# K's float16 high part moved from VectorE to ScalarE, with low weight halves moved forward in VectorE's order

## Chip, cores and metric

The kernel runs on the 8 NeuronCores of one Trainium2 chip, each with its own 2 of the 16 batch items and no exchange between cores. The metric is the device time in microseconds of the slowest core.

## The reference

An audio tower of three blocks, in float32, over x of 16 x 64 x 2048:

```python
h = conv1d(x, conv_in_w, pad=3)                       # 64 -> 128 channels, 7 taps
h = gelu(groupnorm1(h, gn1_w, gn1_b))
h = conv1d(h, dw_w, stride=2, pad=2, groups=H) + dw_b # 5 taps, 2048 -> 1024
h = gelu(groupnorm1(conv1d(h, pw_w), gn2_w, gn2_b))   # 128 tokens of 1024 for each item
n = layernorm(h)
q, k, v = n @ Wq, n @ Wk, n @ Wv                      # 16 heads of 64
q, k = rotary(q), rotary(k)
h = h + softmax(causal(q @ k.T) / 8) @ v @ Wo
n = layernorm(h)
gate = softmax over the 16 best of 64 experts of (n @ Wq_w.T @ keys.T)
h = h + (gate * (n @ A_w.T)) @ B_w.T * 2
```

## The kernel before

Each core holds its two items (B = 2) as 2 x 128 tokens. Nearly every float32 product is done as three float16 products: each operand is split in a high part (the value rounded to float16, with a power of two as scale for weights) and a low part (what is left), and TensorE adds high x high, low x high and high x low in PSUM (`products`, L743). For weights and for most activations ScalarE makes the high part and VectorE the low one, in one instruction that reads the float32 value and the high part.

Weights come as 20 pieces of 128 x 2048 float32 (1 MB each) through a ring of eight `raw` buffers that SyncE fills: four of V, eight of K and Q, four of Wo, two of A, two of B. ScalarE squares every piece (`square`, L457), since its scale hangs on the sum of squares, and later writes the high part (`kq_weight` L476, `o_weight` L490, `a_weight` L496). VectorE makes the low part in halves of 1024 columns: `weight_half(step, half)`, L1369. Steps 0 to 7 are the K/Q pieces, K and Q in turn for each of four quads of heads; steps 8 to 11 are Wo's. The second half of a K/Q step signals `kq_low`, for which TensorE's product with that piece waits (L863) and SyncE's load into the freed slot (L376). A's halves are `a_half(i, half)` (L1384), made as `kq` tiles, as A and B take over the buffers of K and Q.

Attention goes over four quads n (QUADS) of four heads, as two pairs of heads j each:

- TensorE, `project_qk(n, which)` (L863): K (which = 0) or Q (which = 1) of the quad for 256 tokens, 48 matmuls of 256 columns, even half, then odd half. Other work is put between its steps by a table of places (L1035 to L1052): the quad's scores `score(n)` (L884), the transposes of probabilities `transpose_p(j)` (L909) and their products with V, `weigh_v(j)` (L917). The odd half waits until VectorE has read the odd half before (`summed`).
- ScalarE: `e_part` (L558) copies the even half to SBUF, `exps(j)` (L546) makes eight exponentials of 128 columns for two heads and items, `pt_part(j)` and `o_part(j)` make high parts of the transposed probabilities and of the output of a pair.
- VectorE: `qk_part(n, which)` (L1403) adds and subtracts even and odd half (L1412, L1413) into `sums`, multiplies by the rotary table (L1416), rounds to the high part `qk_hi` (a cast, L1421) and subtracts for the low part `qk_lo`. `maxima(j)` (L1425) reads the scores' maxima, `invert(j)` (L1434) the sums of exponentials, `pt_part(j)` (L1440) and `o_part(j)` (L1445) make low parts.
- GpSimd: `divide(j)` (L427) scales the pair's probabilities, 128 x 512 float32 from SBUF to SBUF; later it does the roots of the layer norms (L420).

All engines run lists that are written out by hand; an instruction behind a waiting one waits too. VectorE's list for attention is at L1563 to L1632, ScalarE's at L644 to L701.

After attention `project_out` (L934) multiplies by Wo, and VectorE adds to the residual (`residual`, L1449), takes moments (`token_moments`), waits for GpSimd's root and writes the normalized tokens `xn` (`layer_norm`, L1258), item 0 ahead of item 1. TensorE transposes them (L815), ScalarE and VectorE split them (`xt_part`). `score_experts(b)` (L1076) makes the router's scores and `expand(b)` (L1087) the product with A; that of item 0 takes its first four steps, waits for A's second low half (`aw_low` of 2), takes two more, makes item 1's transposes, and ends. `choose` and `gate_z` then gate it, and the product with B ends the kernel.

Of the kernel before, what the change touches and what calls it, by code (L numbers as in the profile page):

```python
# [91 lines left out]
def audio_tower_kernel(nc, x, token_w, pointwise_w, par, w_all, router, const, out):  # L92
# [4 lines left out]
    def sb(name, shape, dt, stack=whole):  # L97
        return stack.enter_context(nc.sbuf_tensor(name, shape, dt))

    def sem(name):  # L100
        return whole.enter_context(nc.semaphore(name))
# [82 lines left out]
    sums = sb("sums", [P, 2, GT], F32, attention_only)  # L184
    qk_hi = sb("qk_hi", [P, 2, 2, GT], F16, attention_only)
# [135 lines left out]
    rotated = sem("rotated")  # L321
    qk_high = sem("qk_high")
    qk_low = sem("qk_low")
    scores = sem("scores")
# [36 lines left out]
    def kq_part(n, which, part):  # L361
        at = (2 * which + part) * PIECE
        return kq[n % 2][:, at:at + PIECE]

    with whole, attention_only, nc.Block("audio_tower") as block:
# [76 lines left out]
        def _(act):  # L442
            def copy(dst, src, **kw):
                return act.activation(dst, src, ACT.Copy, **kw)  # L444
# [24 lines left out]
            def high(dst, piece, scale_col, signal):  # L469
                copy(dst, raw[piece % RING][:, :], scale=scl[:, scale_col:scale_col + 1]).then_inc(signal, 1)  # L470
# [5 lines left out]
            def kq_weight(n, which):  # L476
                act.wait_ge(kq_scaled, n + 1)
                if n == 0:

                    act.wait_ge(conv_done, B * NBLK)  # L480
                elif n == 1:

                    act.wait_ge(dw_done, 2 * B)
                else:

                    act.wait_ge(qk_made, 2 * (n - 2) + which + 1)
                col = KQ_ + 2 * n + which
                high(kq_part(n, which, 0), KQ_PIECES[2 * n + which], col, kq_high)
# [57 lines left out]
            def exps(j):  # L546
                act.wait_ge(bias_made, j + 1)
                if j > 1:

                    act.wait_ge(divided, j - 1)  # L550
                for hh in range(2):
                    for b in range(B):
                        c = hh * B + b
                        act.activation(prob[j % 2][:, c, :], s_ps[:, 2 * (j % 2) + hh, b * P:(b + 1) * P],  # L554
                                       ACT.Exp, bias=nb[j % 2][:, c:c + 1], scale=u_exp[j // 2],
                                       accum_out=rsum[j % 2][:, c:c + 1]).then_inc(exp_made, 1)

            def e_part(n, which):  # L558

                i = 2 * n + which  # L560
                act.wait_ge(e_made, i + 1)
                if i > 0:

                    act.wait_ge(summed, i)
                copy(even[:, :], qk_ps[0][:, which * GT:(which + 1) * GT]).then_inc(e_copied, 1)

            def pt_part(j):
                act.wait_ge(pt_made, j + 1)
                if j >= 2:
                    act.wait_ge(o_made, j - 1)  # L570
                copy(pt_hi[j % 2][:, :, :].rearrange("p a t -> p (a t)"), t_ps).then_inc(pt_high, 1)
# [73 lines left out]
            e_part(0, 0)  # L645
            square(10)
            kq_weight(1, 1)
            e_part(0, 1)
            square(11)

# [3 lines left out]
            e_part(1, 0)  # L654
            exps(0)
            exps(1)
            pt_part(0)
            e_part(1, 1)
            kq_weight(2, 1)
# [7 lines left out]
            square(15)  # L667
            exps(2)
            exps(3)
            pt_part(2)  # L670
            e_part(2, 1)
            kq_weight(3, 1)
# [7 lines left out]
            o_part(3)  # L680
            exps(4)
            exps(5)
            pt_part(4)
            e_part(3, 1)
            o_weight(1)
# [486 lines left out]
        def _(dve):  # L1172
# [131 lines left out]
            def low(dst, src, scale_col, hi):  # L1304
                return dve.scalar_tensor_tensor(out=dst, in0=src, scalar=scl[:, scale_col:scale_col + 1], in1=hi,  # L1305
                                                op0=ALU.mult, op1=ALU.subtract)
# [20 lines left out]
            def router_weight():  # L1327
                chain.link(scale_of(G_, G_ + 1))
                chain.link(dve.tensor_scalar(out=gr_hi[:, :], in0=g32[:, :], scalar1=scl[:, G_:G_ + 1],
                                             scalar2=None, op0=ALU.mult))  # L1330
                low(gr_lo[:, :], g32[:, :], G_, gr_hi[:, :]).then_inc(router_split, 1)
# [37 lines left out]
            def weight_half(step, half):  # L1369

                if step < len(KQ_PIECES):
                    kq_weight(step // 2, step % 2, (half,))
                else:
                    o_weight(step - len(KQ_PIECES), half)
# [9 lines left out]
            def a_half(i, half):  # L1384
                ab_half(a_hi, a_lo, A_PIECES, A_, aw_high, aw_low, i, half)
# [5 lines left out]
            def xt_part(t, f):  # L1391
                dve.wait_ge(xt_high, 2 * t + f + 1)
                b = t % B
                at = (slice(None), slice(f * 4, f * 4 + 4), slice(b * P, (b + 1) * P))
                subtract(xt_lo[at], bank(token_bank[b][f]).rearrange("p (k t) -> p k t", k=4),
                         xt_hi[at]).then_inc(xt_low, 1)
# [6 lines left out]
            def qk_part(n, which):  # L1403

                i = 2 * n + which
                dve.wait_ge(qk_made, i + 1)
                if i > 0:

                    dve.wait_ge(qk_low, i)
                dve.wait_ge(e_copied, i + 1)  # L1410
                odd = qk_ps[1][:, which * GT:(which + 1) * GT]
                dve.tensor_tensor(out=sums[:, 0, :], in0=even[:, :], in1=odd, op=ALU.add)  # L1412
                dve.tensor_tensor(out=sums[:, 1, :], in0=even[:, :], in1=odd, op=ALU.subtract).then_inc(summed, 1)  # L1413
                dve.wait_ge(summed, i + 1)
                both = sums[:, :, :].rearrange("p sd (b t) -> p sd b t", b=B)
                dve.tensor_tensor(out=both, in0=both, in1=rot.unsqueeze(2).to_broadcast([P, 2, B, P]),  # L1416
                                  op=ALU.mult).then_inc(rotated, 1)
                dve.wait_ge(rotated, i + 1)
                if n > 0:
                    dve.wait_ge(scores, n)  # L1420
                dve.tensor_copy(qk_hi[:, :, which, :], sums[:, :, :]).then_inc(qk_high, 1)  # L1421
                dve.wait_ge(qk_high, i + 1)
                subtract(qk_lo[:, :, which, :], sums[:, :, :], qk_hi[:, :, which, :]).then_inc(qk_low, 1)

# [9 lines left out]
            def invert(j):  # L1434
                dve.wait_ge(exp_made, (j + 1) * NH)
                if j > 1:
                    dve.wait_ge(divided, j - 1)
                dve.reciprocal(rinv[j % 2][:, :], rsum[j % 2][:, :]).then_inc(inverted, 1)  # L1438

            def pt_part(j):  # L1440
                dve.wait_ge(pt_high, j + 1)
                subtract(pt_lo[j % 2][:, :, :].rearrange("p a t -> p (a t)"), t_ps,
                         pt_hi[j % 2][:, :, :].rearrange("p a t -> p (a t)")).then_inc(pt_low, 1)

            def o_part(j):  # L1445
                dve.wait_ge(o_high, j + 1)
                subtract(o_lo[:, j, :], o_ps[:, 0:GT], o_hi[:, j, :]).then_inc(o_low, 1)
# [33 lines left out]
            for odd in range(2):  # L1481
                n = 4 - odd
# [80 lines left out]
            kq_weight(1, 0)  # L1563
            qk_part(0, 0)
            weight_half(3, 0)

            qk_part(0, 1)
            kq_scale(2, 2)
# [4 lines left out]
            invert(0)  # L1573
            qk_part(1, 0)
            invert(1)
            pt_part(0)
            weight_half(4, 1)
            o_part(0)
            pt_part(1)

            qk_part(1, 1)
            weight_half(5, 0)
            o_part(1)
            maxima(2)
            maxima(3)
            weight_half(5, 1)
            invert(2)
            qk_part(2, 0)
            invert(3)
            pt_part(2)  # L1590
            weight_half(6, 0)
            o_part(2)
            weight_half(6, 1)
            pt_part(3)
            one_scale(O_, o_total, o_totalled, o_scaled, V_, u_vo, 1.0)

            qk_part(2, 1)
            weight_half(7, 0)
            weight_half(7, 1)
            maxima(4)  # L1600
            maxima(5)
# [2 lines left out]
            invert(4)  # L1604
            qk_part(3, 0)
            invert(5)
            pt_part(4)
            weight_half(8, 1)
            weight_half(9, 0)
            o_part(4)  # L1610
            pt_part(5)

            qk_part(3, 1)
            weight_half(9, 1)
            o_part(5)
            maxima(6)
# [6 lines left out]
            pt_part(6)  # L1623
            one_scale(A_, a_total, a_totalled, a_scaled, None, None, None)
            o_part(6)
            weight_half(11, 1)
            pt_part(7)
            a_half(0, 0)
            o_part(7)
            a_half(0, 1)  # L1630
# [3 lines left out]
            a_half(1, 0)  # L1634
            layer_norm(B)
            router_weight()
            xt_part(B, 0)
            xt_part(B, 1)
            one_scale(B_, b_total, b_totalled, b_scaled, A_, u_ab, SCALING)
            residual(1, 0)  # L1640
            residual(1, 1)
            token_moments(B + 1)
            a_half(1, 1)

            def choose(b):

# [105 lines left out]
```

## Time and profile before

| what | value |
|---|---|
| runs shown | 191.79 and 205.22 us, median 198.5 us |
| profiled execution | 191.88 us |
| its span, slowest core (7) | 190.1 us |
| spans of cores 0 to 7 | 187.7, 188.3, 188.9, 188.8, 189.2, 187.7, 189.5, 190.1 us |
| mean granted clock, cores 0 to 7 | 1.000, 0.990, 0.991, 0.991, 0.991, 1.000, 0.991, 0.991 |
| TensorE matmuls busy | 174.5 us (92%) |
| VectorE busy | 157.5 us (83%) |
| ScalarE busy | 133.9 us (70%) |
| GpSimd busy | 18.3 us (10%) |

The span reaches from a core's first to its last instruction; the execution's time is that of the slowest core with what lies around it. Busy time is an average over stages with different limits: convolution (to about 48 us), V and layer norm (to 71), attention (to 149), output projection, router and experts (to the end). Times in the rows are microseconds from the start of the span of the core that is named; PE is TensorE, DVE VectorE, ACT ScalarE, POOL GpSimd.

### The profile page before, as it was taken

To read this page: it belongs to the slowest core of one execution; us is meant where nothing else is said; L and a number is where in the kernel's file an instruction comes from. 1 tells how busy PE (TensorE), PEld (TensorE's weight loads), DVE (VectorE), ACT (ScalarE), POOL (GpSimd) and SP (SyncE) were. 2 spreads that over 40 slices of the span, in tenths; PEclk is the share of its full clock that TensorE was granted. 3 is DMA by queue.
4 is the path that set the end of the run, shared out by engine and by line. 5 is a ranking of instruction groups with operands and counts; after the bars stand their busy time and mean duration, and the time that the engine had idled before them with its cause. 6 is when DMAs were issued, how large, how long until landed. Compare 5 with 4: busy or idle time off the path is not lost.

```text
span 190.1 us, 3444 instructions; the slowest of 8 cores (187.7 to 190.1 us)
## 1 busy us (share of the span) xinstructions
PE 174.5 (92%) x1319; PEld 116.5 (61%) x1319; DVE 157.5 (83%) x333; ACT 133.9 (70%) x201; POOL 18.3 (10%) x30
## 2 busy tenths in 40 slices
PE   7699999999999999999999878988998999499994
PEld 2487687876544448887787766863544455165453
DVE  2598797679788997899998788999988988878952
ACT  4599495989888969999999699489457934431100
POOL 1000101031120000000300300040060030300000
PEclk9999999999999999999999999999999999879999
DMA  4499995000499699560514326140000000000032
GB/s 92 106 269 339 352 317 222 0 0 2 143 269 305 214 360 276 205 221 3 221 34 191 114 110 222 40 184 3 0 0 0 3 2 0 0 3 0 0 110 110
DMA packets 4831, 23.97 MB, mean 126 GB/s; under 512 B 768, under 2 KB 1408, under 8 KB 2256
## 3 DMA queue, kind: packets, MB, share of 16 engines
q1 hardware_dynamic: 4656, 23.54, 37.6%
q10 hardware_dynamic: 160, 0.23, 0.9%
q8 instruction: 10, 0.16, 0.3%
q14 instruction: 5, 0.04, 0.1%
HBM read 22.72 MB, written 1.05 MB: 125 GB/s over the span
## 4 chain that ended last, share of the span: by engine, by line
PE 45%; DVE 33%; ACT 11%; issue 5%; DMA 3%; POOL 1%; ACTq 0%; DVEq 0%
PE banks L745 18%; DVE kq L1305 7%; PE banks L843 4%; PE banks L850 4%; DMA xn<-token_w 3%; ACT kq L444 3%; PE banks L859 3%; ACT pair L444 3%; PE banks L771 3%; DVE mx L1428 2%; DVE vo_lo L1305 2%; ACT square_out L466 2%; DVE sums L1416 2%; PE banks L781 2%; DVE h_res L1453 2%
## 5 line engine op out<-in xcount | busy, mean ns | idle before, releaser
L745 PE MATMUL banks<-xt_hi,kq 128*128 128x256 f16 x256 | 45.2, 273 | 2.1 <-DVE kq L1305 2.0
L466 ACT ACTIVATE square_out<-raw 128x2048 bf16<-128x2048 f32 x20 | 38.2, 1911 | 0.8 <-DMA raw<-w_all 0.3
L745 PE MATMUL banks<-xt_lo,kq 128*128 128x256 f16 x128 | 34.9, 272 | 0.0
L1305 DVE SCALAR_TENSOR_TENSOR kq<-raw,scl,kq 128x1024 f16<-128x1024 f32 x24 | 30.7, 1296 | 2.1 <-ACT kq L444 1.8
L745 PEld LDWEIGHTS banks<-xt_hi,kq 128*128 128x128 f16 x256 | 25.3, 99 | 6.9 <-DVE kq L1305 2.6
L444 ACT ACTIVATE kq<-raw,scl 128x2048 f16<-128x2048 f32 x12 | 23.9, 1999 | 3.0 <-DVEq L1361 3.0
L1305 DVE SCALAR_TENSOR_TENSOR vo_lo<-raw,scl,vo_hi 128x1024 f16<-128x1024 f32 (+1 forms) x14 | 20.5, 1474 | 0.0
L554 ACT ACTIVATE prob<-banks,nb,unscale 128x128 f32<-128x128 f32 x32 | 14.2, 464 | 4.8 <-DVE nb L1431 4.8
L771 PE MATMUL banks<-split,cwh_dup 128*128 128x512 f32 (+1 forms) x63 | 15.3, 379 | 1.6 <-ACT cwh_dup L444 1.5
L432 POOL TENSOR_TENSOR pn<-prob,rinv 128x512 f32<-128x512 f32 x8 | 9.3, 1159 | 75.7 <-DVE rinv L1438 72.4
L444 ACT ACTIVATE vo_hi<-raw,scl 128x2048 f16<-128x2048 f32 x8 | 15.8, 1996 | 0.0
L424 POOL TENSOR_TENSOR rstd<-var,half_neg 128x1 f32<-128x1 f32 x8 | 8.2, 1027 | 70.3 <-DVE var L1203 43.7
L771 PEld LDWEIGHTS banks<-split,cwh_dup 128*128 128x128 f32 x63 | 11.0, 188 | 4.4 <-ACT cwh_dup L444 1.7
L745 PE MATMUL banks<-vo_hi,o_hi 128*128 128x512 f16 x32 | 12.2, 380 | 1.3 <-DVE sums L1413 0.9
L745 PEld LDWEIGHTS banks<-xt_lo,kq 128*128 128x128 f16 x128 | 12.5, 98 | 1.3
L745 PE MATMUL banks<-kq,xt_hi 128*128 128x512 f16 x32 | 10.1, 398 | 2.6 <-DVE kq L1305 2.6
L745 PE MATMUL banks<-vo_lo,o_hi 128*128 128x512 f16 x32 | 12.1, 379 | 0.0
L745 PE MATMUL banks<-vo_hi,o_lo 128*128 128x512 f16 x32 | 12.1, 379 | 0.0
L444 ACT ACTIVATE xt_hi<-banks 128x512 f16<-128x512 f32 x8 | 4.5, 595 | 8.5 <-PE banks L824 8.5
L444 ACT ACTIVATE pair<-xs 64x512 fp32r<-64x512 f32 (+7 forms) x14 | 9.3, 687 | 0.2
L781 PE MATMUL banks<-pair,cwl_pair 128*128 128x512 f32 x32 | 8.6, 396 | 0.0
L444 ACT ACTIVATE pt_hi<-banks 128x512 f16<-128x512 f32 x8 | 4.8, 600 | 4.5 <-PE banks L914 4.5
(175 smaller groups left out, 353.4 us busy)
## 6 DMA issues: line engine op xcount, KB each, us to landing
raw<-w_all SPq DMA_DIRECT2D x20, 1024.0 KB, 8.0
out<-raw SPq DMA_DIRECT2D x3, 256.0 KB, 2.5
cst<-const SPq DMA_DIRECT2D x1, 320.0 KB, 6.3
xs<-x SPq DMA_DIRECT2D x1, 259.2 KB, 5.6
xs<-x SPq DMA_DIRECT2D x2, 128.0 KB, 5.0
out<-raw SPq DMA_DIRECT2D x2, 128.0 KB, 1.8
xs<-x SPq DMA_DIRECT2D x1, 252.8 KB, 6.4
xn<-token_w ACTq DMA_DIRECT2D x1, 128.0 KB, 5.4
```

What stands on the lines that cost most here:

```text
L424: pool.tensor_tensor(out=rstd[:, i:i + 1], in0=var[:, i:i + 1], in1=half_neg[:, :], op=ALU.pow).then_inc(root_made, 1)
L432: pool.tensor_tensor(out=pn[:, :, :], in0=prob[j % 2][:, :, :], in1=rinv[j % 2][:, :].unsqueeze(2).to_broadcast([P, NH, P]), op=ALU.mult). ...
L444: return act.activation(dst, src, ACT.Copy, **kw)
L466: act.activation(square_out[:, :], raw[piece % RING][:, :], ACT.Square, accum_out=sq[:, sq_col(piece):sq_col(piece) + 1]).then_inc(squared, 1)
L554: act.activation(prob[j % 2][:, c, :], s_ps[:, 2 * (j % 2) + hh, b * P:(b + 1) * P], ACT.Exp, bias=nb[j % 2][:, c:c + 1], scale=u_exp[j // 2],
L745: last = pe.matmul(o, l, r, start=first, stop=end)
L771: pe.matmul(dst, cwh_dup[:, k * H:(k + 1) * H], split[b][:, c0 + k:c1 + k], start=(k == 0 and c0 % BLK == 0), stop=False)
L781: last = pe.matmul(conv_ps[b][blk], cwl_pair[:, m * H:(m + 1) * H], pair[b][:, t0 + 2 * m:t0 + 2 * m + BLK], start=False, stop=(m == 3))
L843: pe.matmul(v_ps[b, f], xt_hi[:, k, tokens], vo_hi[:, c:c + BLK], start=k == 0, stop=False)
L850: pe.matmul(v_ps[b, f], xt_lo[:, k, tokens], vo_hi[:, c:c + BLK], start=False, stop=False)
L859: last = pe.matmul(v_ps[b, f], xt_hi[:, k, tokens], vo_lo[:, c:c + BLK], start=False, stop=k == KC - 1)
L1305: return dve.scalar_tensor_tensor(out=dst, in0=src, scalar=scl[:, scale_col:scale_col + 1], in1=hi, op0=ALU.mult, op1=ALU.subtract)
```

## The change

ScalarE gets `k_high(n)`, which rounds K's rotated sums to `qk_hi`; VectorE's `qk_part` does so for Q alone. The subtraction for K's low part becomes `split_qk(n, 0)`, called one item later in VectorE's list. In that list weight halves go forward: (4,1), (6,1) and (8,1) ahead of `pt_part` of an even pair, and (5,0), (5,1), (6,0) and (7,0) a place earlier; (9,0) goes behind `qk_part(3, 1)`, and `pt_part(7)` ahead of (11,1). `a_half(1, 1)` goes from behind the second item's moments to ahead of `xt_part(B, 0)`.

```diff
+            def k_high(n):
+
+                act.wait_ge(rotated, 2 * n + 1)
+                if n > 0:
+                    act.wait_ge(scores, n)
+                copy(qk_hi[:, :, 0, :], sums[:, :, :]).then_inc(qk_high, 1)
+
             def pt_part(j):
...
             kq_weight(1, 1)
+            k_high(0)
             e_part(0, 1)
...
             exps(0)
             exps(1)
+            k_high(1)
             pt_part(0)
...
             exps(2)
             exps(3)
+            k_high(2)
             pt_part(2)
...
             exps(4)
             exps(5)
+            k_high(3)
             pt_part(4)
...
                 dve.wait_ge(rotated, i + 1)
-                if n > 0:
-                    dve.wait_ge(scores, n)
-                dve.tensor_copy(qk_hi[:, :, which, :], sums[:, :, :]).then_inc(qk_high, 1)
+                if which == 1:
+                    if n > 0:
+                        dve.wait_ge(scores, n)
+                    dve.tensor_copy(qk_hi[:, :, which, :], sums[:, :, :]).then_inc(qk_high, 1)
+                    split_qk(n, which)
+
+            def split_qk(n, which):
+                i = 2 * n + which
                 dve.wait_ge(qk_high, i + 1)
                 subtract(qk_lo[:, :, which, :], sums[:, :, :], qk_hi[:, :, which, :]).then_inc(qk_low, 1)
...
             weight_half(3, 0)
+            split_qk(0, 0)
...
             qk_part(1, 0)
             invert(1)
+            weight_half(4, 1)
             pt_part(0)
-            weight_half(4, 1)
+            split_qk(1, 0)
+            weight_half(5, 0)
             o_part(0)
             pt_part(1)

             qk_part(1, 1)
-            weight_half(5, 0)
+            weight_half(5, 1)
             o_part(1)
             maxima(2)
             maxima(3)
-            weight_half(5, 1)
+            weight_half(6, 0)
             invert(2)
             qk_part(2, 0)
             invert(3)
+            weight_half(6, 1)
             pt_part(2)
-            weight_half(6, 0)
+            split_qk(2, 0)
             o_part(2)
-            weight_half(6, 1)
+            weight_half(7, 0)
             pt_part(3)
             one_scale(O_, o_total, o_totalled, o_scaled, V_, u_vo, 1.0)

             qk_part(2, 1)
-            weight_half(7, 0)
             weight_half(7, 1)
             maxima(4)
             maxima(5)
...
             qk_part(3, 0)
             invert(5)
+            weight_half(8, 1)
             pt_part(4)
-            weight_half(8, 1)
-            weight_half(9, 0)
+            split_qk(3, 0)
             o_part(4)
             pt_part(5)

             qk_part(3, 1)
+            weight_half(9, 0)
             weight_half(9, 1)
...
             o_part(6)
+            pt_part(7)
             weight_half(11, 1)
-            pt_part(7)
             a_half(0, 0)
...
             router_weight()
+            a_half(1, 1)
             xt_part(B, 0)
             xt_part(B, 1)
             one_scale(B_, b_total, b_totalled, b_scaled, A_, u_ab, SCALING)
             residual(1, 0)
             residual(1, 1)
             token_moments(B + 1)
-            a_half(1, 1)
```

## Rows read from the trace of the kernel before

**Rows 1.** Waits of PE, core 7: who waited for whom, total, times, longest.
```profile
PE banks L745 <- DVE kq L1305: 4.6, 3, 2.6
```

**Rows 2.** PE in order of time, core 7: start, us, instruction, [idle before <-releaser].
```profile
105.34 0.28 PE L745 MATMUL banks<-xt_hi,kq 128*128 128x256 f16 x1 [1.04 <-DVE kq L1305]
...
113.34 0.28 PE L745 MATMUL banks<-xt_hi,kq 128*128 128x256 f16 x1 [0.97 <-DVE kq L1305]
...
118.05 0.61 PE L896 MATMUL banks<-mask_bf,ident_bf 128*128 128x256 bf16 x4 [0.63 <-DVE qk_lo L1176]
```

**Rows 3.** PE in order of time, core 7, behind the last wait for A.
```profile
164.57 0.69 PE L745 MATMUL banks<-kq,xt_hi 128*128 128x512 f16 x2 [2.57 <-DVE kq L1305]
...
166.76 1.82 PE L824 MATMUL banks<-cst,xn 128*128 128x128 f32 x8
...
170.00 0.20 PE L745 MATMUL banks<-gr_hi,xt_hi 128*128 128x64 f16 x1
```

**Rows 4.** PE in order of time, core 5, the same stretch.
```profile
162.85 0.60 PE L745 MATMUL banks<-kq,xt_hi 128*128 128x512 f16 x2 [2.57 <-DVE kq L1305]
...
167.04 0.20 PE L745 MATMUL banks<-gr_hi,xt_hi 128*128 128x64 f16 x1 [0.55 <-DVE xt_lo L1176]
```

**Rows 5.** DVE in order of time, core 7, around K of the second quad.
```profile
91.25 0.17 DVE L1438 RECIPROCAL rinv<-rsum 128x4 f32<-128x4 f32 x1
...
92.12 0.97 DVE L1416 TENSOR_TENSOR sums<-sums,cst 128x512 f32<-128x512 f32 x1
93.12 0.43 DVE L1421 CAST qk_hi<-sums 128x512 f16<-128x512 f32 x1
93.58 0.69 DVE L1176 TENSOR_TENSOR qk_lo<-sums,qk_hi 128x512 f16<-128x512 f32 x1
...
94.85 1.71 DVE L1305 SCALAR_TENSOR_TENSOR kq<-raw,scl,kq 128x1024 f16<-128x1024 f32 x1
```

**Rows 6.** Groups of ACT by shape, core 7: busy us, mean ns, idle before.
```profile
L505 ACT ACTIVATE square_out<-g 128x512 bf16<-128x512 f32 x1 | 0.6, 629 | 0.1
```

**Rows 7.** ACT in order of time, core 7.
```profile
87.08 2.00 ACT L444 ACTIVATE kq<-raw,scl 128x2048 f16<-128x2048 f32 x1
...
89.32 0.46 ACT L554 ACTIVATE prob<-banks,nb,unscale 128x128 f32<-128x128 f32 x1
...
111.25 0.39 ACT L444 ACTIVATE o_hi<-banks 128x256 f16<-128x256 f32 x1
```

**Rows 8.** DVE in order of time, core 7, the later items of attention.
```profile
102.28 0.69 DVE L1428 TENSOR_REDUCE mx<-banks 128x4 f32<-128x512 f32 x1 [0.59 <-PE banks L751]
...
109.23 0.69 DVE L1176 TENSOR_TENSOR pt_lo<-banks,pt_hi 128x512 f16<-128x512 f32 x1 [0.92 <-ACT pt_hi L444]
...
111.67 0.42 DVE L1176 TENSOR_TENSOR o_lo<-banks,o_hi 128x256 f16<-128x256 f32 x1 [0.56 <-ACT o_hi L444]
...
117.91 2.47 DVE L1305 SCALAR_TENSOR_TENSOR kq<-raw,scl,kq 128x1024 f16<-128x1024 f32 x2
120.30 0.68 DVE L1428 TENSOR_REDUCE mx<-banks 128x4 f32<-128x512 f32 x1
...
135.06 0.69 DVE L1428 TENSOR_REDUCE mx<-banks 128x4 f32<-128x512 f32 x1
...
138.06 1.25 DVE L1305 SCALAR_TENSOR_TENSOR vo_lo<-raw,scl,vo_hi 128x1024 f16<-128x1024 f32 x1
```

**Rows 9.** POOL in order of time, core 7: the second and seventh division of probabilities.
```profile
94.44 1.04 POOL L432 TENSOR_TENSOR pn<-prob,rinv 128x512 f32<-128x512 f32 x1 [1.90 <-DVE rinv L1438]
...
138.22 1.99 POOL L432 TENSOR_TENSOR pn<-prob,rinv 128x512 f32<-128x512 f32 x1 [10.45 <-DVE rinv L1438]
```

**Rows 10.** DVE in order of time, core 7, ahead of the second router scores.
```profile
157.05 1.28 DVE L1176 TENSOR_TENSOR xt_lo<-banks,xt_hi 128x512 f16<-128x512 f32 x2
...
163.24 1.27 DVE L1305 SCALAR_TENSOR_TENSOR kq<-raw,scl,kq 128x1024 f16<-128x1024 f32 x1
164.95 1.00 DVE L1273 TENSOR_SCALAR xn<-h_res,ln_mv,rstd 128x512 f32<-128x512 f32 x2 [0.44 <-POOL rstd L424]
```

## The prediction

> **What bounds the kernel now.** I read the waits of TensorE first, since it is the busiest engine. One releaser leads: VectorE's low weight parts, 4.6 us in three waits [rows 1]. TensorE's order of time shows where they lie: 1.04 at 105.34, 0.97 at 113.34, then 0.63 at 118.05 for K/Q's low part [rows 2], and 2.57 at 164.57 for the second half of A's low part [rows 3]. Behind that one, matmuls run longer for a while: eight transposes take 1.82 us on core 7, and the second router scores start 5.43 us after the resumption, at 170.00 [rows 3]. On core 5, which waited the same 2.57 and whose granted clock stayed at 1.000, they start 4.19 after it, and VectorE holds them for the last 0.55 [rows 4]. So the fall of TensorE's clock to half (2.4 to 1.2 GHz) on core 7 cost 1.24 us there.
>
> Behind 170.0 TensorE runs nearly without a wait, so the kernel's time is the start of those scores plus 20.1 us of span. Two chains end there: TensorE through the first expansion, and VectorE through residuals, moments, the root on POOL, xn, choice and xt_lo. Ahead of that, in the attention stage, VectorE is the engine with work left over; ScalarE comes close.
>
> **The change, part by part.** I go from mark to mark in VectorE's order and ask how much earlier (-) or later (+) it stands there than now.
>
> *K's high part.* VectorE loses four casts of 0.46 (93.12 to 93.58 [rows 5]), 1.84 in all. ScalarE gains four copies of 128x512 from SBUF. None stands in the trace; the nearest row is the 128x512 square from SBUF, 0.63 [rows 6], which I take less the 0.13 by which an instruction there overlaps the next: 0.50 of ScalarE's time. The ends are 0.26 (a 256-column copy, 0.39 [rows 7], less the same) and 0.63.
>
> *To the first inversion, now at 91.25 [rows 5].* Here ScalarE has no slack: a weight runs from 87.08 to 89.08 and the exponentials follow at 89.32 [rows 7]. The extra copy, less 0.08 of a wait that it swallows, moves them by 0.42, and four exponentials later the inversion comes at 91.52; what VectorE saved on item 0 is idle time before it. **+0.27.**
>
> *To the third maxima, 102.28 [rows 8].* One half more is done by then, +1.20 (two take 2.39, from 117.91 to 120.30 [rows 8]). A cast goes, -0.46. Half (4,1), now ahead of the low probabilities, starts before POOL's division instead of 0.41 behind it and isn't stretched from 1.28 to 1.71: -0.43 [rows 5, 9]. POOL pays: a division takes 1.04, but 1.99 where such a half began 0.16 ahead of it [rows 8, 9], so the odd one ends near 95.65, and split_qk behind it is stretched by 0.27, as the multiplication is now at 92.12 (0.97 against 0.69 for the like subtraction at 93.58 [rows 5]). Half (5,0), a place earlier, finds ScalarE's high half 0.5 late: a wait of 0.56. Gone are the 0.59 for scores [rows 8] and two of 0.08. Sum: 1.20 - 0.46 - 0.43 + 0.27 + 0.56 - 0.75 = +0.39, and with the 0.27 the mark is **+0.66**, half (5,1) being done. TensorE's second score is as late, so its 1.04 goes but it arrives 0.65 later: 105.34 becomes 104.95.
>
> *To half (7,1), now in the pair at 117.91.* Three halves on either side. A cast goes (-0.46), and waits of 0.92, 0.56 [rows 8] and 0.24 go; new are 0.91 for the third pair's o_hi, which stands behind a 2.0 us weight on ScalarE (at 111.25 now [rows 7]), and 0.24 of stretched split. -1.03, which makes **-0.35** at the mark, 117.6. TensorE's 0.97 goes too, but its score at 118.05 needs this item's low part: it comes there early and waits until 117.7. Of the waits of 1.04, 0.97 and 0.63, 2.64 together, 0.35 is gained and the rest is one new wait.
>
> *To the last pair's maxima, 135.06.* One half fewer (-1.20: the maxima at 120.30 come near 119.1), and a cast less (-0.46). Back come 0.25 for scores, 0.83 for the fifth pair's o_hi, which half (9,0) no longer covers, 0.25 of stretched split and 0.06; 0.42 of stretch on (8,1) and (9,0) goes. That is -0.69; adding start times one by one gives -0.58, and I take the smaller: **-0.9** at the mark. Half of the casts' 1.84 arrives.
>
> *To the residuals.* The order is as now but for the last pair's low probabilities ahead of half (11,1). TensorE's wait for these goes, but the last output's low part is held by ScalarE's A weight on both sides: -0.87 stays.
>
> *The A half.* Now it starts at 163.24, while VectorE waits for POOL's root; xn starts at 164.95 whatever it does [rows 10]. Ahead of xt_lo (157.05) that cover is gone: +1.19 on the chain of xt_lo, residuals, variance, root and xn, against the 0.87 gained. xn's first tile is ready not at 165.47 but near 165.8. TensorE waits 0.8 for xt_lo, expands from 159.4 with 18 matmuls of 0.216 and is through at 163.3; then it waits 2.5 us for xn in place of 2.57 for the A half. **The stall changes its owner.** Where the clock doesn't fall the scores start at 169.1, 0.32 after now's 168.76 (164.57 + 4.19). Where it falls: four transposes 0.90, twice, to 167.6, and six matmuls at 0.22 to 0.43 each, 168.9 to 170.2; I take 170.0, as now.
>
> *Moved DMAs and queues.* Low K/Q halves free the slots of pieces 16 to 19; all four come earlier, and I find no wait for a load in the attention stage, so 0 (a late one would show as ScalarE waiting for raw). POOL's queue holds only divisions and roots, counted above.
>
> The sum: 0 on a core whose clock falls, and six of eight fell. The profiled execution took 191.88 (span 190.1 and 1.8 around it), so 191.9. Of the two runs shown, 191.79 lies beside it and 205.22 far off; their median of 198.5 is of neither, and I predict against the profiled one.
>
> **A rule weighed against the rows.** A half begun under a division lasts 1.71 for 1.28, a division begun under a half 1.99 for 1.04 [rows 5, 9]. By the Trainium skill, page "SBUF — State Buffer", section "Who interferes with whom", of a VectorE instruction with two SBUF inputs and a GpSimd one that reads SBUF, the one that starts second is blocked until the other has finished. The trace agrees: the half begun at 94.85 gains 0.43, what was left of the division less the half's own start. By that rule each of three odd divisions ends up to 0.9 late, as summed above; were both only slowed in proportion, -0.87 would be -0.75 and the time 0.1 more. The rule speaks against placing halves just behind the inversions.
>
> **The rivals.** *All named waits go.* If moving halves simply removed 1.04, 0.97, 0.63 and 2.57, and the clock's 1.24, the time would be 191.88 - 6.45 = 185.4. For it: these are TensorE's largest waits in those stages. Against: VectorE has the same halves to do, behind each wait stands its next product, and xn, which TensorE needs next, comes later by the A half's move. 6%.
> *VectorE's saving comes whole and the clock holds.* If ScalarE's copies hide, -1.84 comes in place of -0.87, and the scores start at 169.1 - 0.97: -1.87, 190.0. For it: two of eight cores kept their clock behind the same stall, and a third of the loss hangs on the unmeasured copy. Against: the slowest core decides. 22%.
> *The other side: ScalarE's copy holds the exponentials.* At 0.63 a copy that delays exponentials or pt_hi at every item, not the first alone, eats each cast it saves: -0.87 becomes +0.4, so 193.2; with one more fall of the clock, at the new gap before the third score, 194.4. It decides from the second item with a copy on ScalarE's path. For it: ahead of the first inversion ScalarE follows itself. Against: VectorE's new waits of 0.91 and 0.83 lie behind weights of 2.0 us, which a copy moves little. 15%.
> *The move doesn't take effect,* since split_qk's wait for ScalarE holds VectorE as the cast did: this costs under 0.3 and stays inside the forecast.
> My forecast, a stall that changes owner, 191.0 to 192.8, has the other 57%.
>
> **How the numbers follow.** The likeliest is 191.9. To hold 8 in 10 the range takes in the second rival and the third: 189.2 to 194.6; the first stays out. A measurement of this kernel tells about 2% from no change, that is 188.0 to 195.7. Faster by more: the first rival and a little of the second, 0.08. Slower by more: the third with two falls of the clock, 0.05. The rest is 0.87.
>
> **What would show it.** Right: four casts fewer on VectorE and four copies of about 0.6 on ScalarE; TensorE's waits at 105 and 113 gone, that for K/Q's low part not shorter than 0.6; its wait for the A half gone, with one of 2 to 2.7 us for xn in its place; three odd divisions near 2 us. Wrong: no long wait of TensorE for xn, or the last pair's maxima more than 1.8 earlier, or later, than now; then the sum over attention has failed.

## The result, and the profile after

| | before | after |
|---|---|---|
| median of the runs | 191.61 us | 190.44 us (189.24 to 190.91) |
| ratio, 95% interval | | 0.9942 [0.9926, 0.9959] |
| profiled execution, its span | 191.88, 190.1 us (core 7) | 190.63, 188.8 us (core 1) |
| cores whose mean granted clock is below 0.995 | 6 of 8 | 2 of 8 (cores 1 and 2) |

The change gains 0.6%: inside the 2% that count as no change, 1.5 us below the predicted 191.9 and inside its range. Most of these kernels run one or both dies at a granted clock near 0.85 in some executions, which are left out of all ratios, as such cores are out of all means.

Core 7 kept its clock this time, so it shows the chains undisturbed. Its span begins differently: VectorE's first sums start at 78.66 where they started at 79.12 before, so 0.46 is added to a time of after when it is set beside one of before. First, what TensorE waits for on core 7 (us in total, times, longest), and the same waits in order of time (start, us, [idle before <- releaser]):

```profile
PE banks L835 <- DVE xn L1284: 1.7, 2, 1.4
PE banks L756 <- DVE xt_lo L1187: 1.7, 2, 0.9
PE banks L756 <- ACT prob L554: 1.4, 1, 1.4
PE banks L762 <- DVE sums L1424: 1.3, 1, 1.3
```

```profile
101.14 0.61 PE L907 MATMUL banks<-mask_bf,ident_bf 128*128 128x256 bf16 x4 [0.22 <-DVE qk_lo L1187]
...
115.42 0.25 PE L762 MATMUL banks<-pt_hi,v_hi 128*64 128x128 f16 x2 [1.32 <-DVE sums L1424]
...
117.34 0.61 PE L907 MATMUL banks<-mask_bf,ident_bf 128*128 128x256 bf16 x4 [0.63 <-DVE qk_lo L1187]
...
136.79 0.39 PE L756 MATMUL banks<-vo_hi,o_hi 128*128 128x512 f16 x1 [1.40 <-ACT prob L554]
...
164.59 1.11 PE L835 MATMUL banks<-cst,xn 128*128 128x128 f32 x8 [1.44 <-DVE xn L1284]
...
167.79 0.20 PE L756 MATMUL banks<-gr_hi,xt_hi 128*128 128x64 f16 x1 [0.80 <-DVE xt_lo L1187]
```

The low weight parts, 4.6 us of waiting in [rows 1], are gone from the list. In place of 1.04, 0.97 and 0.63 [rows 2] stand 0.22, 1.32 and 0.63, and 1.40 is new. In place of 2.57 for the A half [rows 3] TensorE waits 1.44 for xn. The second router scores start at 168.25 on the clock of before: 0.51 ahead of the 168.76 of a core that keeps its clock, 1.75 ahead of 170.00 [rows 3].

VectorE's marks on core 7, answering [rows 8, 10], then GpSimd's, answering [rows 9]:

```profile
102.59 0.69 DVE L1444 TENSOR_REDUCE mx<-banks 128x4 f32<-128x512 f32 x1
...
118.78 0.69 DVE L1444 TENSOR_REDUCE mx<-banks 128x4 f32<-128x512 f32 x1 [0.30 <-PE banks L762]
...
133.88 0.68 DVE L1444 TENSOR_REDUCE mx<-banks 128x4 f32<-128x512 f32 x1
...
155.86 1.28 DVE L1316 SCALAR_TENSOR_TENSOR kq<-raw,scl,kq 128x1024 f16<-128x1024 f32 x1
157.05 1.28 DVE L1187 TENSOR_TENSOR xt_lo<-banks,xt_hi 128x512 f16<-128x512 f32 x2
...
163.17 0.15 DVE L1266 TENSOR_SCALAR var<-ln_mv 128x1 f32<-128x1 f32 x1
163.98 1.00 DVE L1284 TENSOR_SCALAR xn<-h_res,ln_mv,rstd 128x512 f32<-128x512 f32 x2 [0.66 <-POOL rstd L424]
```

```profile
107.81 1.82 POOL L432 TENSOR_TENSOR pn<-prob,rinv 128x512 f32<-128x512 f32 x1 [1.01 <-PE banks L925]
...
151.52 1.52 POOL L424 TENSOR_TENSOR rstd<-var,half_neg 128x1 f32<-128x1 f32 x1 [10.34 <-DVE var L1266]
163.40 0.55 POOL L424 TENSOR_TENSOR rstd<-var,half_neg 128x1 f32<-128x1 f32 x1 [10.37 <-DVE var L1266]
```

The last two rows are one instruction with the same shape: the root of the first routed tokens, beside an A half, takes 1.52; that of the last tokens, which the change left alone, 0.55. Before, that one took 1.52 as well:

```profile
163.40 1.52 POOL L424 TENSOR_TENSOR rstd<-var,half_neg 128x1 f32<-128x1 f32 x1 [9.17 <-DVE var L1255]
```

So xn starts at 164.44 on the clock of before, 0.51 earlier than 164.95 [rows 10], where I had it 0.32 later.

### The profile page after: what moved, and what is told of

Same layout as the page of the kernel before. It is cut to its first block, busy times and chain, and to the rows that moved or that the text cites. A ratio compares the mean times of both kernels' runs of the same rounds, so it can differ in the third digit from the quotient of the medians.

```text
span 188.8 us, 3446 instructions; the slowest of 8 cores (186.2 to 188.8 us)
## 1 busy us (share of the span) xinstructions
PE 173.8 (92%) x1319; PEld 116.5 (62%) x1319; DVE 155.7 (82%) x329; ACT 135.9 (72%) x205; POOL 19.2 (10%) x30
## 4 chain that ended last, share of the span: by engine, by line
PE 41%; DVE 23%; ACT 18%; issue 12%; DMA 3%; POOL 1%; SPq 0%; POOLq 0%; ACTq 0%; DVEq 0%
PE banks L756 16%; ACT square_out L466 5%; PE banks L854 4%; PE banks L861 4%; DVE kq L1316 4%; ACT kq L444 4%; ACT pair L444 3%; PE banks L870 3%; PE banks L782 3%; DMA xs<-x 3%; DVE sums L1427 2%; PE banks L792 2%; DVE vo_lo L1316 2%; ACT prob L554 2%; PE banks L1147 1%
## 5 line engine op out<-in xcount | busy, mean ns | idle before, releaser
L1316 DVE SCALAR_TENSOR_TENSOR vo_lo<-raw,scl,vo_hi 128x1024 f16<-128x1024 f32 (+1 forms) x14 | 20.0, 1441 | 0.0
L432 POOL TENSOR_TENSOR pn<-prob,rinv 128x512 f32<-128x512 f32 x8 | 11.2, 1397 | 74.1 <-DVE rinv L1454 69.5
L782 PE MATMUL banks<-split,cwh_dup 128*128 128x512 f32 (+1 forms) x63 | 14.8, 377 | 0.9 <-DVE split L1187 0.9
L424 POOL TENSOR_TENSOR rstd<-var,half_neg 128x1 f32<-128x1 f32 x8 | 7.2, 906 | 71.0 <-DVE var L1214 43.2
L756 PE MATMUL banks<-kq,xt_hi 128*128 128x512 f16 x32 | 9.5, 379 | 0.0
L515 ACT ACTIVATE g<-banks,gbias,gscale 128x1026 f32<-128x1026 f32 (+1 forms) x4 | 4.7, 1200 | 4.7 <-DVE gbias L1228 4.7
```

Of the source, the lines that this page charges most:

```text
L424: pool.tensor_tensor(out=rstd[:, i:i + 1], in0=var[:, i:i + 1], in1=half_neg[:, :], op=ALU.pow).then_inc(root_made, 1)
L432: pool.tensor_tensor(out=pn[:, :, :], in0=prob[j % 2][:, :, :], in1=rinv[j % 2][:, :].unsqueeze(2).to_broadcast([P, NH, P]), op=ALU.mult). ...
L756: last = pe.matmul(o, l, r, start=first, stop=end)
L782: pe.matmul(dst, cwh_dup[:, k * H:(k + 1) * H], split[b][:, c0 + k:c1 + k], start=(k == 0 and c0 % BLK == 0), stop=False)
```

## The experiments

The theory when these began: the moved A half costs VectorE 1.19 and gives 0.97 back, since it had held GpSimd's root; the attention is 0.73 shorter; TensorE's clock no longer falls at the wait for xn. Each chain is measured on a core whose clock held over that stretch: the attention from VectorE's first sums to the xn of the first routed tokens, the tail from there to the second router scores. The span is the mean over all cores and runs.

| kernel | ratio to before | attention | tail | span | cores below 0.995 |
|---|---|---|---|---|---|
| before | 1 | 75.14 | 14.50 (15.74 with a fall) | 188.4 to 188.6 | 47 to 58% |
| after | 0.9942 [0.9926, 0.9959] | 74.41 | 14.72 | 187.5 | 17% |
| A half alone | 0.9932 [0.9901, 0.9964] | 75.14 | 14.72 | 188.0 | 0% |
| all but the A half | 0.9981 [0.9963, 0.9999] | 74.42 | 15.92 with a fall | 188.2 | 73% |
| all but the copy | 0.9975 [0.9957, 0.9992] | 75.98 | 14.72 | 189.0 | 0% |
| copy alone | none | 75.59 | falls | 189.3 | 76% |
| A half and scale | 0.9902 [0.9862, 0.9943] | 74.39 | 14.71 | 187.3 | 0% |
| after, scale, no copy | none | 74.77 | 14.71 | 187.7 | 0% |
| after and scale | 0.9851 [0.9825, 0.9877] | 73.44 | 14.72 | 186.3 | 0% |
| after, scale, O half | 0.9837 [0.9811, 0.9862] | 73.06 | 14.71 | 186.1 | 0% |

**The A half alone.** Against the kernel before:

```diff
             router_weight()
+            a_half(1, 1)
             xt_part(B, 0)
...
             token_moments(B + 1)
-            a_half(1, 1)
```

> The kernel before with one edit alone: the late A half stands behind the router's weights, not behind the last token moments. Theory (GpSimd's root was itself held by the A half, so the move frees it): the root of the last tokens lasts 0.55 where it lasted 1.52; the half adds 1.19 ahead of it and the root gives 0.97 back, so the last xn comes 0.22 later than before, TensorE waits for it 1.4 to 1.7, and the granted clock stays at 1.0 there on most cores; the attention stays as before. Against a median of 191.6 that is +0.22 and, where the fall of the clock that cost 1.24 is gone, 190.6 (ratio 0.995). Rival (the prediction's own step: xn is late by the whole half, the root as long as ever): root 1.52, TensorE's wait 2.5, the clock falls as before, 192 to 192.8 (ratio 1.002 to 1.006).

Core 6, TensorE and GpSimd in order of time:

```profile
165.19 1.11 PE L824 MATMUL banks<-cst,xn 128*128 128x128 f32 x8 [1.43 <-DVE xn L1273]
```

```profile
164.00 0.55 POOL L424 TENSOR_TENSOR rstd<-var,half_neg 128x1 f32<-128x1 f32 x1 [10.37 <-DVE var L1255]
```

The attention stays at 75.14, the tail grows by 0.22, no core falls, and the ratio is 0.9932. The theory's 0.22 is met; the prediction's own step (root 1.52, wait 2.5) has fallen. What this move gains is the fall of the clock that it spares, less the 0.22. By the slowest core's time (of two executions) it does alone as much as the whole change (0.9942, the intervals overlap); that copy and order add anything shows in the mean span, 188.0 here and 187.5 with them.

**All but the A half.** The changed kernel with that edit undone.

> The changed kernel with the late A half put back behind the last token moments; k's high part on ScalarE and the order of the K/Q halves stay as changed. Theory: the root lasts 1.52 again, TensorE waits 2.5 to 2.6 for the A half and its clock falls there on most cores; what is left is the attention's 0.7 (last maxima and residuals earlier): 190.9 (ratio to the kernel before 0.996), 0.4 to 0.5 above the changed kernel. Rival 1 (the A half brings it all): 191.5 to 191.7. Rival 2 (the A half's place is of no account once the attention is shorter): 190.4, as the changed kernel.

The root lasts 1.52 and TensorE waits 2.57 again; the tail is 1.20 longer, with its fall, than after's. The shorter attention alone leaves a ratio of 0.9981, a smaller gain than the theory's 0.996, which stands just outside the interval: on many cores the clock falls behind the gap at 115 and again in the tail. Both rivals are out, the first barely, as the interval ends at 0.9999.

**Without the copy, and with the copy alone.** The first is the changed kernel with k's high part as a cast of VectorE and its low part right behind it; the second is the kernel before with `k_high` on ScalarE and `split_qk` behind the even pair's low probabilities.

> The changed kernel with k's high part back as a cast by VectorE, its low part directly behind it; the order of the K/Q halves and the A half's place stay as changed. Theory (the four casts of 0.4 to 0.5 off VectorE are what shortens its chain between two pairs): most of the attention's 0.7 is lost, the last maxima are as late as before or 0.3 earlier, the inversions are 0.3 earlier, and the time is 190.8 to 191.2 (ratio 0.996 to 0.998). Rival (ScalarE's copies, 0.62 each ahead of pt_hi, and the later low part cost more than the casts, and the halves' order is what gains): the gap of TensorE behind the third scores (1.3 for the sums, 0.6 for qk_lo) goes, no core's clock falls there, and the time is 190.1 or less.

> The kernel before with one edit alone: k's high part by ScalarE, its low part one item later on VectorE; the halves and the A half stand as before. Theory: VectorE saves four casts, the maxima of the later pairs come 0.3 to 0.7 earlier, the tail is as before (root 1.52, TensorE waits 2.5 for the A half, clock falls): 191.0 to 191.3 (ratio 0.997 to 0.998). Rival (ScalarE's copy holds the exponentials' successors and TensorE as much as the cast held VectorE): 191.6 or more (ratio 1.0 or above).

Alone the halves' order makes the attention 0.84 longer, alone the copy 0.45; together they make it 0.73 shorter. So the first run's 0.9975 lies where the theory had it for another reason: the attention loses more than its gain, and the tail's fall is gone. In the second the theory fails and the rival's time comes: no ratio, but the two executions that can be compared took 191.69 and 191.97, beside 191.20 to 191.97 of before. TensorE on core 6 says why, first without the copy, then with the copy alone:

```profile
94.57 0.25 PE L758 MATMUL banks<-pt_hi,v_hi 128*64 128x128 f16 x2 [1.24 <-DVE pt_lo L1183]
...
109.63 0.25 PE L758 MATMUL banks<-pt_hi,v_hi 128*64 128x128 f16 x2 [1.00 <-DVE pt_lo L1183]
...
126.62 0.25 PE L758 MATMUL banks<-pt_hi,v_hi 128*64 128x128 f16 x2 [1.28 <-DVE pt_lo L1183]
```

```profile
104.91 0.28 PE L756 MATMUL banks<-xt_hi,kq 128*128 128x256 f16 x1 [1.04 <-DVE kq L1316]
...
112.92 0.28 PE L756 MATMUL banks<-xt_hi,kq 128*128 128x256 f16 x1 [0.98 <-DVE kq L1316]
```

Without the copy, VectorE goes through cast and low part (1.1 us) before it comes to the half that now stands ahead of the low probabilities, and those are late each time. With the copy alone the halves still stand behind, and TensorE waits for them as before. What VectorE saves there it spends in waiting for ScalarE's high part of the probabilities, 1.95 on core 6 where it waited 0.92 [rows 8]:

```profile
108.81 0.69 DVE L1187 TENSOR_TENSOR pt_lo<-banks,pt_hi 128x512 f16<-128x512 f32 x1 [1.95 <-ACT pt_hi L444]
```

Counted from the first sums, the first inversion is 0.31 later than before, and the third and fifth maxima and the halves that TensorE waits for are 0.25 to 0.26 later. So the copy opens a wait, and the halves' new order puts work into it.

**The gap of 1.32.** Ahead of it VectorE does eight small instructions for the output weights' scale (113.10 to 114.37 on core 7 of after), and a little earlier it waits 0.79 for o_hi. Against the changed kernel:

```diff
             split_qk(2, 0)
+            one_scale(O_, o_total, o_totalled, o_scaled, V_, u_vo, 1.0)
             o_part(2)
...
             pt_part(3)
-            one_scale(O_, o_total, o_totalled, o_scaled, V_, u_vo, 1.0)
```

> The changed kernel with one edit more: the scale of the output weights (eight small instructions of VectorE, 1.27 with their first start and last end) stands in front of the third pair's o_lo, where VectorE waits 0.79 for o_hi, and not in front of the sums of the third quad's Q half. Theory (the attention's saving is partly spent in a new gap of TensorE, 1.32 at 115.4 on core 7, in which VectorE does that scale; behind it the clock of about one core in eight falls, and the slowest core is that one): the gap shrinks to 0.3 or less, the later maxima and the residuals come 0.9 to 1.1 earlier, no clock falls there, and the time goes from 190.4 to 188.3 to 189.5 (ratio to the kernel before 0.983 to 0.990). Rival (VectorE's chain and not TensorE sets the pace there, or the falls go on elsewhere): the gap moves to the next wait, 190.0 to 190.4 (0.992 to 0.994).

TensorE on core 7:

```profile
114.30 0.25 PE L762 MATMUL banks<-pt_hi,v_hi 128*64 128x128 f16 x2 [0.35 <-DVE sums L1424]
...
116.21 0.61 PE L907 MATMUL banks<-mask_bf,ident_bf 128*128 128x256 bf16 x4 [0.63 <-DVE qk_lo L1187]
```

The gap shrinks from 1.32 to 0.35 (I had 0.3 or less), the attention by 0.97 to 73.44, and the clock falls on no core: 188.96 us, 0.9851. The clock's part is seen on core 1 (PE, PEld, DVE, ACT and POOL busy us, then the granted clock), first of the changed kernel around its gap, then of this one:

```profile
112.00:115.00 3.00, 2.02 (x19) 1.57 (x16) 2.58 (x12) 2.91 (x3) 0.00 (x0) 1.00 0.32 134
115.00:118.00 3.00, 2.02 (x29) 1.27 (x32) 2.90 (x5) 2.94 (x5) 0.00 (x0) 0.94 0.01 3
118.00:121.00 3.00, 3.00 (x57) 2.31 (x58) 1.92 (x4) 0.60 (x4) 0.00 (x0) 0.50 0.38 79
```

```profile
105.00:120.00 15.00, 14.02 (x183) 11.72 (x181) 14.13 (x32) 13.81 (x30) 2.86 (x2) 1.00 0.38 137
```

In the changed kernel core 1 drops to 0.50 right behind the gap; its xn of the first tokens comes 1.03 later after the first sums than on core 7 (75.44 against 74.41). That is the execution's slowest core.

Is it the scale's place alone? Two runs ask that: the A half and the scale on the kernel before, and the run with the early scale, without the copy.

> The kernel before with the A half's move and the early scale of the output weights alone: the cast stays on VectorE, and the K/Q halves stand as before. Theory (copy and halves are needed together; without them VectorE's low halves hold the third scores): the scale fills VectorE's wait of 0.55 for o_hi at 111.1 and takes away one of 0.24 behind it, so the fifth maxima come 0.6 to 0.8 earlier than with the A half alone and the ratio to the kernel before is 0.989 to 0.991, above the 0.985 of the changed kernel with the same scale. Rival (the place of the scale is worth its whole 1.0 to 1.3 in any order, and copy and halves bring nothing): 0.985 or less.

> The changed kernel with the early scale, and with k's high part back as a cast of VectorE: the order of the halves, the A half's move and the scale, without ScalarE's copy. Theory (the copy is what lets the moved halves stand in front of the low probabilities without making them late): TensorE still waits 1.0 to 1.3 for the low probabilities of the even pairs, the scale's 0.7 to 1.0 is saved behind the gap at 115, and the ratio is 0.991 to 0.994. Rival (with the scale out of the way the copy brings nothing): 0.985 to 0.987, as with it.

In the first the scale alone is worth 0.75 of attention (75.14 to 74.39), as much as copy and halves together (74.41), and the ratio is 0.9902. TensorE's wait for the half grows there from 0.97 to 1.76, here on core 7, and the 0.63 behind it goes:

```profile
112.37 0.28 PE L745 MATMUL banks<-xt_hi,kq 128*128 128x256 f16 x1 [1.76 <-DVE kq L1305]
```

Without the copy the gap goes too, but the waits of 1.24, 1.00 and 1.28 for the low probabilities stay: 74.77, 1.33 behind the run with the copy. The scale's place is worth 1.21 there (75.98 to 74.77), more than the 0.7 to 1.0 that I expected, so its worth hangs on the order around it: 0.75, 0.97 or 1.21. Both theories hold by the chains, but for that size; the second run has no ratio, and the first one's interval is wide.

**The gap of 1.40.** Behind the last Q half two output halves now stand in front of the last maxima. Against the run with the early scale:

```diff
             split_qk(3, 0)
+            weight_half(9, 0)
             o_part(4)
...
             qk_part(3, 1)
-            weight_half(9, 0)
             weight_half(9, 1)
```

> As the run with the early scale, and the first low half of the second output piece in front of the fifth pair's o_lo, where VectorE waits 0.79 for o_hi, in place of behind the last Q half. Theory (the second gap that the change made, 1.40 for the last exponentials, comes from the two output halves that now stand together in front of the last maxima): the scores of the last quad come 0.4 later by that half, the last maxima 0.7 to 0.8 earlier, TensorE's wait for the exponentials falls from 1.40 to some 0.6, and the time is 0.5 to 0.8 below the run with the early scale alone, 187.7 to 188.9. Rival (the last exponentials' gap is followed by others that take it up: o_lo, xn): no difference of more than 0.3 to that run.

TensorE on core 7:

```profile
127.67 0.39 PE L756 MATMUL banks<-vo_hi,o_hi 128*128 128x512 f16 x1 [0.85 <-DVE sums L1424]
...
133.94 0.39 PE L756 MATMUL banks<-vo_hi,o_hi 128*128 128x512 f16 x1 [0.27 <-ACT prob L554]
```

The wait for the exponentials falls to 0.27, but 0.85 for the sums is new. The attention gains 0.38, half of what I expected: the rival, that other gaps take it up, is nearer. At 188.59 us, 0.9837, it is the fastest of all runs here, with an interval that overlaps that of the early scale alone.

**What holds the root.** Two runs, one with the first tokens' half moved behind their xn as well, one with a lighter half in the old place:

```diff
-            a_half(1, 0)
             layer_norm(B)
+            a_half(1, 0)
```

> The changed kernel with the A half of the first tokens' stretch, too, moved from behind the token moments to behind the xn. Theory (an operation of VectorE with two operands in SBUF that begins just ahead of GpSimd's root holds it): the root of the first routed tokens lasts 0.55 where it lasted 1.52, their xn starts 0.97 earlier, the xt_lo behind it about 0.2 later; TensorE's wait for that xn (0.28) goes, its wait for xt_lo grows by the same, and the time stays within 0.3 of the changed kernel (190.2 to 190.7). Rival (the root of the last tokens was short for another reason, such as its place in GpSimd's queue or what DMAs ran): the root of the first tokens lasts 1.5 as before.

> The kernel before, with the late A half in its old place but as an operation that reads one operand from SBUF (the scaled raw weights; the subtraction of the high part is left out, so that the low part of this half is the whole weight). Theory (two operands in SBUF hold the root): the root of the last tokens lasts 0.55 to 0.6 although VectorE is busy beside it, and xn starts 0.6 or more earlier if the half itself isn't longer than 1.0. Rival 1 (any VectorE operation that reads SBUF holds it): the root lasts until the half ends, 0.55 and what was left of the half, 1.0 to 1.5. Rival 2 (the root is late by GpSimd's own start): 1.52.

The first on core 0, then GpSimd and VectorE of the second on core 7:

```profile
151.53 0.55 POOL L424 TENSOR_TENSOR rstd<-var,half_neg 128x1 f32<-128x1 f32 x1 [10.35 <-DVE var L1266]
```

```profile
162.47 0.99 POOL L424 TENSOR_TENSOR rstd<-var,half_neg 128x1 f32<-128x1 f32 x1 [9.17 <-DVE var L1255]
```

```profile
162.30 0.74 DVE L1644 TENSOR_SCALAR kq<-raw,scl 128x1024 f16<-128x1024 f32 x1
...
163.49 1.00 DVE L1273 TENSOR_SCALAR xn<-h_res,ln_mv,rstd 128x512 f32<-128x512 f32 x2 [0.44 <-POOL rstd L424]
```

The first settles that the half makes the root long: with it out of the way the first root takes 0.55 too. The ratio, 0.9956 [0.9932, 0.998], is that of after: that xn comes 0.97 earlier, but the scores of the last tokens 1.20 later behind it, as TensorE's wait moves from xn to xt_lo (0.88 to 1.63 on core 1). The second, at 0.9963 [0.9943, 0.9982], refutes my wording and fits its first rival: one operand in SBUF, and the root still lasts 0.99 and ends 0.42 behind the half's end. Before, it ended 0.41 behind (163.24 + 1.27 against 163.40 + 1.52). So the root waits until the VectorE instruction is through, and a lighter half only ends sooner.

## Why the prediction came out as it did

- **The time.** 190.44 lies below the 191.0 to 192.8 of the forecast itself. It is inside the range because that was widened to 189.2 to take in the second rival; for the forecast's own mechanism that is luck.
- **Attention: the sum held.** First inversion +0.27, measured +0.32; third maxima +0.66, +0.77; fifth maxima near 119.1, 119.24; last maxima -0.9, -0.72; residuals -0.87, and -0.73 at the xn of the first tokens. (The -1.03 on top of +0.66 makes -0.37 and not -0.35, which changes nothing.) ScalarE's copy was taken at 0.50: it lasts 0.63 and the next begins 0.53 behind its start. The odd divisions, foretold near 2, take 1.90, 1.82 and 1.95. The third scores came at 117.80 against 117.7. Not foretold was that most of that wait lies for the sums, with the scale ahead of them, and none of the terms told that copy and halves each lose alone.
- **The A half: the step that failed.** "xn starts at 164.95 whatever it does" took the root's 1.52 for a property of the root. It was the half's doing. So the term "+1.19 on the chain" measured +0.22, xn came 0.51 earlier and not 0.32 later, and "it waits 2.5 us for xn" was 1.44. My own sign of error, no long wait of TensorE for xn, is what came: the stall did pass from the A half to xn, but at little more than half its length.
- **The rule was at hand.** Of the divisions I had written that a half begun just ahead stretches them, and left the root out. The Trainium skill, page "SBUF — State Buffer", section "Who interferes with whom", says that one port pair is shared by VectorE and GpSimd as an exclusive lock for a whole instruction, taken for a second SBUF input and also by `tensor_scalar` in a two-port mode, and that an operation with at most one SBUF input outside those modes doesn't contend. The rows agree: the light half of 0.74 (1024 columns, against 1.27 with two operands; its mode no row shows) held the root, and VectorE's statistics of a PSUM bank didn't. These are GpSimd and VectorE of the kernel before, on core 7:

```profile
44.84 0.55 POOL L424 TENSOR_TENSOR rstd<-var,half_neg 128x1 f32<-128x1 f32 x1 [3.55 <-DVE var L1255]
```

```profile
44.68 0.69 DVE L1240 BATCH_NORM_STATS2 bn<-banks 128x6 f32<-128x512 f32 x1
```

- **The clock.** I left TensorE's clock falling in the tail. With a wait of 1.44 in place of 2.57 it didn't there, which gives back 1.24 on a core like 7, and it fell where only my third rival had it, at the new gap before the third scores (1.32 and 0.63), on one core in six, which costs such a core 1.03.
- **The account.** Attention -0.73 and tail +0.22 make -0.51; the tail's fall gone, -1.24; the new fall on the slowest core, +1.03; that core's first sums stand at 78.59 where the slowest of before had 79.12, -0.53. The sum is -1.25, and the profiled execution went from 191.88 to 190.63. But the -0.53 is no work of the change: no edit stands ahead of the first sums, and their mean over the eight cores is 77.92 before and 78.03 after. Over all cores an estimate from the table goes without it: -0.51, about -0.6 to -0.7 for a fall of 1.24 on 47 to 58% of the cores, and +0.17 for one of 1.03 on 17%, so -0.9 to -1.1, as the mean span shows. The rival at 190.0, nearest in time, had VectorE's 1.84 arrive whole, which it didn't; its other half, a clock that holds, is what came in the tail.

## What to carry to other kernels

Ask of every stretched duration what was beside it: one instruction at 0.55 and 1.52 in the same trace means that moving the neighbour gives back part of what the move costs, here 0.97 of 1.19. Two edits of one chain needn't add up, since each may open the room that the other fills; test them singly before calling either a gain. And after a change, look for the small work that now stands in front of the new wait: eight tiny instructions, moved into an idle place, gained more (0.9942 to 0.9851) than the change itself.

## What the runs showed of the hardware

A GpSimd root of one column takes 0.55 with no such half beside it, and ends 0.41 to 0.42 behind the end of a VectorE half that began just ahead of it, with one operand or two. TensorE's clock went to half behind gaps of 1.32 and 0.63, at 0.50 from 118 to 121, but not on every core. In the tail it fell on about half of the cores behind a wait of 2.57, and on 48% in the run with the lighter half, whose wait there was 2.04; behind 1.44 it fell on none in the runs that stand at 0% in the table, nor behind the 1.76 at 112 in that of A half and scale. Of the 21 listed executions of the changed kernel the four with no such core took 189.24 to 189.92, the others 189.81 to 190.91. The kernel without the A half's move is the same up to 150 us; of its cores 2 to 7 three fell behind that gap (0.91 to 0.93 between 105 and 120, the others 1.00), five in the tail (0.88 between 158 and 172) and one in neither. Why a gap takes the clock down on some cores and not on others stays open; no run here separates it.
